# Layer 0 of a graph network: separate PSUM banks for the two halves, same-destination matrices compared from SBUF, no unread products

## What was changed

Addends go to bank 0 and bank 1, picked rows to banks 2 and 3 and banks 4 and 5, by half. The decay products move from bank 3 to bank 0, all sums to bank 7 (instead of banks 1 and 7). The keys of a block, relative to its window, are loaded a second time, broadcast over all partitions in BF16, and VectorE compares them in SBUF with a column of relative keys made once ahead of the loop. The two key products and the three unread ones of each block go. VectorE makes both halves of the same-destination matrices after the reduction of the scores, instead of around the second half of the scores.

```diff
-        picked = psum[:, 4 * 512:6 * 512].rearrange("p (t f) -> p t f", t=4)
+        picked = [psum[:, (2 + 2 * hf) * 512:(4 + 2 * hf) * 512].rearrange("p (t f) -> p t f", t=4) for hf in range(2)]
...
+        def sp_load_same_row(e, k):
+            s = k % 2
+            if k >= 2:
+                e.wait_ge(g.same_ready, 2 * (k - 1))
+            e.dma_start(same_row[s], row_bc(near_keys[key_slice(k)])).then_inc(g.d_hl[s], 16)
...
-                    sp_load_keys(e, n - 1, dst_hl, 0)
+                    sp_load_same_row(e, n - 1)
...
-        SUM_BANKS, SUM_BANKS_W = (5, 7), (1, 7)
+        SUM_BANKS, SUM_BANKS_W = (5, 7), (7, 7)
...
+        def dve_w_same(e, k, hf):
+            s = k % 2
+            e.wait_ge(g.d_hl[s], 16 * turns(k, 2))
+            if k >= 2:
+                e.wait_ge(g.sums_pe, 4 * (k - 1))
+            home, at = (near_col[0], k * TPB) if k * TPB < NEAR_A else (near_col[1], k * TPB - NEAR_A)
+            e.tensor_tensor(same[s][:, 4 * hf:4 * hf + 4, :], same_row[s][:, hf * 512:(hf + 1) * 512].rearrange("p (t f) -> p t f", t=4),
+                            bc(home[:, at + 4 * hf:at + 4 * hf + 4], 2, P), ALU.is_equal).then_inc(g.same_ready, 1)
...
-                    dve_same_half(e, i2, 0, dst_col, 0)
                 if b1:
                     dve_w_scores(e, i1, 1)
-                if b2:
-                    dve_same_half(e, i2, 1, dst_col, 0)
...
                     own.mark(e.tensor_reduce(v3(eu), GS[i1 % RING][:, :, 0:D].rearrange("p t (h w) -> p t h w", h=H), AX, ALU.add))
+                if b2:
+                    dve_w_same(e, i2, 0)
+                    dve_w_same(e, i2, 1)
...
-        def pe_keep_busy(e, k):
-
-            e.wait_ge(g.addend_used, 2 * k + 2)
-            for _ in range(3):
-                e.matmul(bank[0][:, :], ident[:, :], Wt4[:, :], start=True, stop=True)
...
-            if at:
-                e.wait_ge(g.addend_used, at)
-            e.matmul(bank[0][:, :], eat[k % RING_EA][:, hf, :], Wt4[:, :], start=True, stop=True).then_inc(g.addend_pe, 1)
+            if hf == 0:
+                e.wait_ge(g.decay_tanh, k + 1)
+            elif k:
+                e.wait_ge(g.addend_used, 2 * k)
+            e.matmul(bank[hf][:, :], eat[k % RING_EA][:, hf, :], Wt4[:, :], start=True, stop=True).then_inc(g.addend_pe, 1)
...
-            if at:
-                e.wait_ge(g.m_used, at)
-                e.wait_ge(g.q_used, at)
+            if k:
+                e.wait_ge(g.m_used, at - 1)
+                e.wait_ge(g.q_used, at - 1)
...
-                if b2:
-                    pe_same_half(e, i2, 0, 0)
                 if b1:
                     pe_w_products(e, i1, 1)
+                if b0:
+                    e.wait_ge(g.d_rows[s0], 48 * turns(i0, 2))
+                    if b1:
+                        e.wait_ge(g.addend_used, 2 * i1 + 1)
+                    e.matmul(bank[0][:, :], wd1_2, dec_2[s0], start=True, stop=True).then_inc(g.hid_pe, 1)
...
-                    pe_same_half(e, i2, 1, 0)
                 if b3:
                     pe_sums(e, i3, D + H, 2, 0, SUM_BANKS_W)
-                if b1:
-                    pe_keep_busy(e, i1)
```

More of the change, by code:

```diff
@@ L184, in __init__ @@
         self.l0_prep = sem("l0_prep")
-        self.spare = [sem(f"spare{i}") for i in range(2)]
+        self.any_keys_read = sem("any_keys_read")
+        self.spare = [sem("spare0")]
         self.hid_pe = sem("hid_pe")
@@ L290, in of_layer0 @@
                 self.type_dve, self.type_pe, self.stage_pe, self.stage_act, self.stage_dve, self.base_ready,
-                self.windows_ready, self.l0_prep, *self.spare, self.hid_pe, self.hid_act,
+                self.windows_ready, self.l0_prep, self.any_keys_read, *self.spare, self.hid_pe, self.hid_act,
                 self.q_pe, self.q_used, self.m_pe, self.m_used, self.decay_pe, self.decay_tanh, self.decay_dve,
@@ L503, in program @@
         dec_2 = [hid[s][0:2 * NDEC, 0:256].bitcast(BF16) for s in range(2)]
+        hl_at, rows4_at = 2 * TPB * (P + D + H + WMAX), 2 * TPB * (P + D + H + WMAX + P // 2)
+        same_row = [arena_c[:, hl_at + s * TPB * P // 2:hl_at + (s + 1) * TPB * P // 2].bitcast(BF16) for s in range(2)]
+        hid_at = rows4_at + 2 * TPB * P + RING_EA * 2 * P + 2 * 2 * P
+        base_col = arena_c[:, rows4_at + TPB * P + 4 * D:rows4_at + TPB * P + 4 * D + NBLK]
+        NEAR_A = 3 * 2 * P
+        near_col = [arena_c[:, hid_at + 2 * P:hid_at + 2 * P + NEAR_A],
+                    arena_c[:, rows4_at + TPB * P + 4 * D + P:rows4_at + TPB * P + 4 * D + P + TT - NEAR_A]]
         add_ix = [sb(f"add_ix{s}", [P, TPB], I32) for s in range(RING_IX)]
@@ L550, in program @@
         RING_P = 3
-        rows4_at = 2 * TPB * (P + D + H + WMAX + P // 2)
         pick_w = (part_buffers("pick_w", base_b, RING_W * 2 * D, 2, [P, TPB, P])
@@ L792, in groups3_before, with keys_read_by @@
             return sum(UNIT3_GROUPS[:u])
+        def keys_read_by(layers):
+            return (g.keys_read, 2 * (layers - 1) * NBLK) if layers else (g.any_keys_read, 0)
         def sp_load_tiled(e, sem, dst_view, ap, w):
@@ L897, in sp_load_keys @@
             s = k % 2
-            if k >= 2 or layers:
-                e.wait_ge(g.keys_read, 2 * (layers * NBLK + k - 1) if k >= 2 else 2 * layers * NBLK)
+            read, base = keys_read_by(layers)
+            if k >= 2 or base:
+                e.wait_ge(read, base + 2 * max(k - 1, 0))
             e.dma_start(hl[s][:, :], rows[0:2, key_slice(k)]).then_inc(g.d_hl[s], 16)
@@ L1434, in act_l0_windows @@
                         e.wait_ge(g.decay_pe, i0 - 1)
-                    e.activation(hid_2[s0], bank[3][:, :], ACT.Relu).then_inc(g.hid_act, 1)
+                    e.activation(hid_2[s0], bank[0][:, :], ACT.Relu).then_inc(g.hid_act, 1)
                 if b2:
@@ L1451, in act_l0_windows @@
                     act_sums(e, i3, D + H, 2, 0, y_stored(i3, 0), SUM_BANKS_W)
-                if b3:
-                    act_sums(e, i3, D + H, 3, 0, y_stored(i3, 0), SUM_BANKS_W)
                 if b0:
@@ L1457, in act_l0_windows @@
                         e.wait_ge(g.decayed, i0 - 1)
-                    e.activation(tlog[s0][:, 3, :], bank[3][0:R, 0:P], ACT.Tanh, bias=bias_col).then_inc(g.decay_tanh, 1)
+                    e.activation(tlog[s0][:, 3, :], bank[0][0:R, 0:P], ACT.Tanh, bias=bias_col).then_inc(g.decay_tanh, 1)
                     e.wait_ge(g.decay_tanh, i0 + 1)
                     e.activation(tlog[s0][:, 3, :], tlog[s0][:, 3, :], ACT.Exp, scale=scale_col[:, 0:1]).then_inc(g.decay_ready, 1)
+                if b3:
+                    act_sums(e, i3, D + H, 3, 0, y_stored(i3, 0), SUM_BANKS_W)
         def act_exponentials(e, k, nh, layers):
@@ L1792, in dve_prologue @@
             e.wait_ge(g.base_pe, 1)
+            e.tensor_copy(base_col, bank[4][:, 0:NBLK])
             e.wait_ge(g.consts_ready, 1)
@@ L1840, in dve_same_half @@
             s = k % 2
-            e.wait_ge(g.keys_read, 2 * (layers * NBLK + k) + hf + 1)
+            read, base = keys_read_by(layers)
+            e.wait_ge(read, base + 2 * k + hf + 1)
             if k >= 2 or layers:
@@ L1870, in dve_w_scores @@
             e.wait_ge(g.addend_pe, 2 * k + hf + 1)
-            e.tensor_tensor(K_, K_, b4(0), ALU.add).then_inc(g.addend_used, 1)
+            e.tensor_tensor(K_, K_, b4(hf), ALU.add).then_inc(g.addend_used, 1)
             e.wait_ge(g.q_pe, 2 * k + hf + 1)
-            e.tensor_tensor(M_, M_, picked[:, :, D:2 * D], ALU.subtract).then_inc(g.m_used, 1)
+            e.tensor_tensor(M_, M_, picked[hf][:, :, D:2 * D], ALU.subtract).then_inc(g.m_used, 1)
             e.wait_ge(g.addend_used, 2 * k + hf + 1)
-            e.tensor_tensor(K_, K_, picked[:, :, 0:D], ALU.mult).then_inc(g.q_used, 1)
+            e.tensor_tensor(K_, K_, picked[hf][:, :, 0:D], ALU.mult).then_inc(g.q_used, 1)
+        def dve_w_same(e, k, hf):
[6 more added lines that the diff above has]
+                            bc(home[:, at + 4 * hf:at + 4 * hf + 4], 2, P), ALU.is_equal).then_inc(g.same_ready, 1)
         def dve_w_low(e, k):
@@ L1886, in dve_l0_windows @@
             e.tensor_tensor(minus_place, minus_place, iota_col, ALU.subtract)
+            own.settle()
+            split = NEAR_A // TPB
+            e.tensor_tensor(near_col[0].rearrange("p (k t) -> p k t", t=TPB), dst_col[:, 0:NEAR_A].rearrange("p (k t) -> p k t", t=TPB),
+                            bc(base_col[:, 0:split], 2, TPB), ALU.subtract)
+            e.tensor_tensor(near_col[1].rearrange("p (k t) -> p k t", t=TPB), dst_col[:, NEAR_A:TT].rearrange("p (k t) -> p k t", t=TPB),
+                            bc(base_col[:, split:NBLK], 2, TPB), ALU.subtract)
             e.memset(half_row, 0.5)
@@ L2410, in pe_same_half @@
                 e.wait_ge(g.same_ready, 2 * (layers * NBLK + k) + hf)
-            e.matmul(bank[2][:, :], hilo_w[:, :], hl[s][:, hf * 512:(hf + 1) * 512], start=True, stop=True).then_inc(g.keys_read, 1)
```

(30 more changed lines are left out.)

## The computation

```python
q_dst = Q[dst] + rel_q[edge_type]
k_src = K[src] + rel_k[edge_type] + (time_emb @ Wt + bt)
v_src = V[src] + rel_v[edge_type]
euclid = sum(q_dst * k_src, axis=-1) / sqrt(DH)
dec_in = concatenate([edge_time, edge_type / denom_t])
decay = exp(decay_scale * tanh(relu(dec_in @ Wd1 + bd1) @ Wd2 + bd2))
man_dist = norm(m[src] - m[dst])              # m: nodes mapped to a ball
logits = (alpha * euclid - (1 - alpha) * hyp_beta * man_dist) * decay
ex = exp(logits - segment_max(logits, dst)[dst])
denom = segment_sum(ex, dst)
agg = segment_sum(v_src * ex / denom[dst], dst)
```

## Where the time went without the edit

| | |
|---|---|
| Median of 3 runs | 4373.16 us (4371.85 to 4377.47) |
| Profiled execution | 4383.0 us, span 4381.3 us |
| Busy: PE, DVE, ACT, POOL | 76%, 75%, 48%, 44% of the span |
| Mean granted TensorE clock | 0.884 |
| Chain that ended last, the gathers of line 1191 | 16% |

### Profiler output for the unedited kernel

How to read it: one execution, slowest core, us unless ns; L and a number is a source line. 1 busy time by engine, 2 the same in 40 slices (tenths; PEclk the granted TensorE clock), 3 DMA queues, 4 the chain that set the end, 5 groups by cost and what they waited for, 6 DMA issues and landing times.

```text
span 4381.3 us, 86419 instructions
## 1 busy us (share of the span) xinstructions
PE 3348.8 (76%) x31445; PEld 2751.8 (63%) x31445; DVE 3293.5 (75%) x6627; ACT 2100.3 (48%) x6042; POOL 1912.9 (44%) x2179
## 2 busy tenths in 40 slices
PE   1399888879999824366655788859699999869995
PEld 1155555545555513366654678746699999769995
DVE  5488877767777744799976877867766666779997
ACT  2356655546666503588863567650222222234443
POOL 0377788858888540000002200000355555448883
PEclk7789988989999957687777889979899999989998
DMA  4677777778888610100002210115244444313332
GB/s 95 214 201 216 215 206 207 209 169 228 227 226 228 183 43 5 38 12 11 11 12 60 90 52 39 47 47 174 89 126 126 123 125 127 92 66 127 127 126 67
DMA packets 382871, 524.57 MB, mean 120 GB/s; under 512 B 78755, under 2 KB 309861, under 8 KB 382303
## 3 DMA queue, kind: packets, MB, share of 16 engines
q1 hardware_dynamic: 328287, 354.60, 27.1%
q0 software_dynamic: 54144, 164.25, 13.8%
HBM read 407.61 MB, written 111.07 MB: 118 GB/s over the span
## 4 chain that ended last, share of the span: by engine, by line
PE 34%; DVE 25%; POOL 20%; issue 9%; ACT 6%; DMA 3%; SPq 2%; DVEq 0%; POOLq 0%; ACTq 0%
POOL arena_a L1191 16%; PE psum L3700 5%; POOL arena_c L1229 4%; PE psum L3716 4%; PE psum L3651 4%; PE psum L3649 4%; PE psum L3616 2%; PE psum L3675 2%; PE psum L3003 2%; PE psum L3288 2%; ACT arena_c L2966 2%; DVE arena_a L3196 2%; PE psum L3698 2%; DVE arena_a L2887 2%; PE psum L3647 2%
## 5 line engine op out<-in xcount | busy, mean ns | idle before, releaser
L1191 POOL DMA_INDIRECT arena_a<-src_table,src_tix x808 | 835.5, 1034 | 427.3 <-issue 385.3
L3420 POOL TENSOR_SCALAR node_hot<-arena_c 128x128 fp32r<-128x128 f32 x575 | 368.2, 652 | 901.8 <-DVE arena_c L3308 567.9
L3438 DVE SCALAR_TENSOR_TENSOR msg_parts<-psum,msg_parts 128x512 fp32r<-128x512 f32 (+2 forms) x644 | 425.3, 660 | 259.7 <-ACT msg_parts L3587 227.5
L3138 POOL TENSOR_SCALAR node_hot_dst<-arena_c 128x128 fp32r<-128x128 f32 x587 | 383.4, 670 | 122.5 <-DVE arena_c L3542 67.6
L3587 ACT ACTIVATE msg_parts<-psum 128x512 fp32r<-128x512 f32 (+2 forms) x325 | 186.4, 574 | 520.6 <-PE psum L3651 520.6
L3003 PE MATMUL psum<-arena_a,arena_c 128*128 128x150 f32 x1800 | 287.6, 329 | 174.5 <-ACT arena_c L2969 174.5
L3649 PE MATMUL psum<-arena_c,arena_a 128*128 128x128 bf16 x3675 | 406.4, 220 | 0.0
L3651 PE MATMUL psum<-arena_c,arena_a 128*128 128x128 bf16 x3675 | 406.4, 220 | 0.0
L3003 PEld LDWEIGHTS psum<-arena_a,arena_c 128*128 128x128 f32 x1800 | 282.0, 223 | 177.6 <-ACT arena_c L2969 177.6
L3128 POOL TENSOR_SCALAR arena_a<-arena_a,arena_c 128x2500 bf16<-128x2500 bf16 x8 | 62.8, 7844 | 706.8 <-DMA arena_a<-bucket_lists 706.8
L1385 ACT ACTIVATE arena_a<-arena_a 128x128 f32<-128x128 f32 x808 | 239.2, 297 | 197.6 <-DVE arena_a L1873 197.4
(11 more groups left out here) (594 smaller groups left out, 9929.0 us busy)
## 6 DMA issues: line engine op xcount, KB each, us to landing
y_rows<-arena_c SPq DMA_DIRECT2D x101, 576.0 KB, 4.3
arena_a<-bucket_rows SPq DMA_DIRECT2D x150, 384.0 KB
arena_b<-near_keys SPq DMA_DIRECT2D x101, 252.0 KB
arena_a<-bucket_rows SPq DMA_DIRECT2D x50, 448.0 KB
arena_a<-bucket_lists SPq DMA_DIRECT2D x25, 896.0 KB
pair_counts<-arena_c SPq DMA_DIRECT2D x25, 800.0 KB
arena_a<-bucket_lists SPq DMA_DIRECT2D x25, 704.0 KB
arena_a<-src_table,src_tix POOLq DMA_INDIRECT x808
```

What stands on the lines that cost most here:

```text
L1191: e.indirect_dma_start(out_, None, table, bass.IndirectOffsetOnAxis(ap=idx, axis=0)).then_inc(sem, 16)
L3138: return e.tensor_scalar(node_hot3[at % RING_H][:, i, :], iota_row, dst_lo[:, b, t:t + 1], None, ALU.is_equal)
L3420: return e.tensor_scalar(node_hot[at % RING_M][:, i, :], iota_row, src_lo[:, b, 2 * k + j:2 * k + j + 1], None, ALU.is_equal)
L3438: e.scalar_tensor_tensor(out=to[:, 1, 0:nt, :], in0=bank[at % 4][:, 0:nt * P].rearrange("p (t f) -> p t f", f=P), scalar=0.0, in1=to[:, 0, ...
```

## On the chip

The edit hardly moved the run time (+0.44%).

The changed kernel took 4395.41 us (median of 8 runs, 4385.92 to 4397.25) against 4375.36 us of the kernel before (8 runs, 4371.85 to 4378.46): a ratio of 1.0044, 95% interval 1.0033 to 1.0055. It is slower.

What follows compares the result with a forecast made beforehand. GpSimd was taken to set the pace in layer 0, its gathers, distances and the pauses before them filling 1049 of 1080 us. Sum: 4373 - 30 + 50 + 10 = 4403 us, range 4325 to 4475.

Steps and rivals of the forecast that it cites:

- 30 us won back from GpSimd's waits: Layer 0: about half of GpSimd's waits, those hanging on TensorE and on VectorE's order, would be won, 30 us.
- 50 us lost because the comparison reads SBUF twice beside the gathers: Layer 0's blocks: the comparison, now reading SBUF on both sides, would hold GpSimd up over 101 blocks, 50 us.
- 10 us lost to a lower TensorE clock: Layer 0: without unread and key products TensorE's clock may sink in patches, its work holding blocks up, 10 us.
- 0.5 us a block: GpSimd's cost per block from the SBUF comparison, taken as 0.5 us out of up to 0.8 us.
- The strongest way to the other side: Layer 0: comparison does not hold GpSimd up, doubled banks remove its waits, 4328 us; faster by over 0.2% had chance 0.30.

## Afterwards

### Why the prediction was right, and where its terms were off

The prediction was 4403 us, slower, from three terms: 30 us won back from GpSimd's waits, 50 us lost because the comparison reads SBUF twice beside the gathers, and 10 us lost to a lower TensorE clock. The kernel took 4395.41 us against 4375.36 us, and in a second comparison 4399.22 against 4382.09 us. The direction and the main cause held. That the sum came within 8 us of the measured time is in part luck: the loss was put about 33 us too high and the gain 11 to 19 us too high, and these errors partly offset each other.

**The main cause of the slower time is the comparison from SBUF: 16 to 17 us in the loop.** With the comparison of the changed kernel made to read picked rows in PSUM (other values in the matrices and FP32 for BF16; all else as it was, the second load of the keys too) the loop of 101 blocks took 1299.2 us instead of 1315.4 and 1316.4 us. That kernel took 4384.79 us against 4384.90 us of before, ratio 1.0002 (0.9992 to 1.0011). In the changed kernel 64 gathers began while the comparison ran; they took 1.20 us on the mean and up to 1.48 us. With the operand in PSUM there were 67 such gathers, and none took more than 0.96 us. Place and type of the operand changed together; which of the two counts was not tested apart. GpSimd's distance operations that began beside the comparison took 1.97 us on the mean from SBUF and 1.67 us from PSUM. The Trainium skill, page "SBUF — State Buffer", section "Who interferes with whom", says that a VectorE instruction with two SBUF inputs contends with a GpSimd instruction that reads SBUF. The trace agrees for the distances (1.97 against 1.67 us), and also for the gathers, whose rows name the index tile `src_tix` as an input (1.32 us for one that began 0.19 us after the comparison, against 0.95 us for one that began 0.17 us after it with the operand in PSUM).

**The step that was mis-sized is 0.5 us a block for it.** It was taken from a gather that lasted 1.75 us beside the messages' multiply. The comparison costs 0.16 us a block on the mean (16 us over 101 blocks), because it depends on how the two engines meet. In the first trace of the changed kernel 55 gathers and 13 distances were held up in 101 blocks, by 0.3 us each on the mean; a gather that had begun before the comparison was not held up at all. In blocks 4 to 27 reading from PSUM was worth 308.1 - 299.8 = 8.3 us, in blocks 27 to 50 4.0 us, and in the 44 blocks from 56 to 100 only 1.4 us. A good meeting looks like this (VectorE and GpSimd of the changed kernel around 1305 us):

```profile
1304.76 0.96 POOL L1209 DMA_INDIRECT arena_a<-src_table,src_tix  x1 [0.30 <-issue]
1304.77 1.31 DVE L1903 TENSOR_TENSOR arena_c<-arena_c 128x512 f32<-128x512 bf16 x2
...
1306.02 0.96 POOL L1209 DMA_INDIRECT arena_a<-src_table,src_tix  x1 [0.30 <-issue]
```

The gather begins 0.01 us before the comparison and is not held up, and the next one begins when the comparison is nearly done. Such meetings are only part of the reason for the small gain late in the loop. From 985 us on 24 gathers of the changed kernel still began beside the comparison; what they took above 0.95 us each adds up to 5.2 us. But with the comparison read from PSUM, other gathers were held up there: of 22 that began beside VectorE's next operation, which also has two inputs in SBUF, 12 took 1.0 us or more (2.9 us above 0.95 us in all), of 21 in the changed kernel none.

**The 30 us won from waits were also too many.** GpSimd's wait for the messages was 39.6 us before and 44.3 us after: it hangs on the chain distance, logits, messages, as the prediction said, and so was not to be won. The wait for the squares fell from 16.7 to 11.2 us. What the separate banks and the new order are worth shows when the comparison is taken out of the way: a loop of 1299.2 us against 1310.0 us, 10.8 us. This was measured at the lower clock, so the clock's loss is already inside it; with the 7.8 us by which the loop shortens when the unread products come back, the gain would be about 19 us, an estimate that no run tested. And the single bank for the sums, which the prediction left out, costs some of it: behind the loop nothing else hides the change of turns between TensorE and ScalarE, a pair of sums takes 1.83 instead of 0.91 us, and the end of the loop 23.0 instead of 17.3 us. With this bank alone on the kernel before, the loop stayed at 1310.2 us and the end took 21.5 us; the times of whole runs, 4387.56 against 4384.90 us, are too close to show it by themselves.

**The clock's 10 us were about right, by a path only half shown.** With the unread products put back into the changed kernel the clock of the window from 985 to 1510 us went from 0.92 to 1.00 and the kernel from 4399.22 to 4390.93 us, 8.3 us. In the kernel before, taking them away alone cost 4393.90 against 4384.90 us (ratio 1.0013, 1.0004 to 1.0022), and there the path is the one foretold, TensorE's work holding the block up: at a clock of 0.80 GpSimd waited 13.5 us for the squares in a stretch where it had waited 1.5 us. In the changed kernel this wait was 2.2 and 1.3 us in the same stretch of its two traces, so that path is all but closed there. The changed kernel's loss is spread: over the loop the lower clock comes with distances that are 3.3 us longer, waits for the squares that are 2.5 us longer and gathers that are 2.1 us longer. Part of this is again the comparison, which met GpSimd more often at the lower clock: 74 gathers and distances began beside it and took 17.3 us above their undisturbed times, against 52 and 12.0 us with the unread products back. That the slower TensorE is what shifts VectorE's operations against the gathers fits this, but no run shows it by itself.

**The strongest way to the other side did not come.** It asked that the comparison should not hold GpSimd up and that the doubled banks should keep its waits away. With the comparison's hold-up gone the kernel was only level with before (1.0002), not 45 us faster: the loop was 10.8 us shorter and the end 5.2 us longer, and the waits for the messages, 43.3 us from 250 to 1330 us, were still there.

The costs in loop and end of the changed kernel's first trace, 5.4 and 5.7 us, add up to 11 us; the medians differ by 20 and 17 us. The kernel before was profiled in an execution of 4383.0 us, some 8 us above its median on that occasion, which fits the gap; where before loses these 8 us was not traced and stays open. The extra DMA traffic (a share of 0.86 for 0.80) is not part of the cause: it was there too when the difference was gone.

### What to carry to other kernels

Where GpSimd issues gathers back to back and sets the pace, as here, a VectorE operation with two SBUF operands can be paid by GpSimd; an operand in PSUM can be worth a TensorE product that looks superfluous. What such an operation costs is read off all the gathers that begin beside it, and stretch by stretch, because it depends on which of the two begins first: one slow gather times the number of blocks came out three times too high. Taking one such operation away can let the next one hold the gathers up. Banks that are made separate for one pair of engines are taken from another; here the loser showed up where nothing overlaps it, at the end of the loop. And a gain that was measured at a lower clock has the clock's loss inside it, so the two must not be counted as separate terms.

### What the hardware showed that was not expected

- A gather that began 0.01 us before the comparison took 0.96 us, one that began 0.19 us after it 1.32 us; the comparison's own time was nearly the same (1.31 and 1.28 us for both halves). Of all the gathers that overlapped the comparison in the changed kernel, those that had begun first took at most 0.96 us.
- Products that nobody reads were worth 8.3 us: without them TensorE's granted clock was 0.92 instead of 1.00 late in the loop, although GpSimd, not TensorE, fills the time there. With the products back 52 instead of 74 of GpSimd's operations began beside the comparison, which explains a part of it.
- The kernel before had medians of 4375.36, 4384.90 and 4382.09 us in three comparisons, a spread of 0.2%, half as large as the effect that was measured.
